# Cross-attention with head size 32: the sums of three tiles of exponentials move to VectorE, and the row maxima are taken in chunks of 512 keys and a rest

## What was changed

With head size 32, VectorE adds the exponentials of tiles 9, 10 and 11 to `sums` after GpSimd's last addition (`join`), and TensorE no longer multiplies these tiles with the column of ones; it does so for tile 12 and for `sums`, and waits for VectorE's third addition before `sums`. The row maxima are taken in three chunks of 512 keys, a head at a time, and one of 66 keys for four heads at once, as with head size 8: 26 jobs instead of 32 of 402 keys. Four jobs instead of eight are taken early.

```diff
--- before.py
+++ after.py
@@ -1007,19 +1007,12 @@
 
     chunks = cuts(S, BANK)
     REST = 66
-    if small:
-        max_jobs = [(qt, (hh,), c) for c in range(3) for qt in range(QT) for hh in range(HG)]
-        max_jobs += [(qt, tuple(range(HG)), 3) for qt in range(QT)]
-    else:
-        max_jobs = [(qt, (hh,), c) for c in range(4) for qt in range(QT) for hh in range(HG)]
-
-    MW = -(-S // 4) + -(-S // 4) % 2
-    max_cols = [(chunks[c][0], BANK) if c < 3 else (S - REST, REST) for c in range(4)] if small else \
-        [(min(c * MW, S - MW), MW) for c in range(4)]
+    max_jobs = [(qt, (hh,), c) for c in range(3) for qt in range(QT) for hh in range(HG)]
+    max_jobs += [(qt, tuple(range(HG)), 3) for qt in range(QT)]
     NM = len(max_jobs)
 
 
-    EARLY, MAX_SLOTS = 6 if small else 8, 10
+    EARLY, MAX_SLOTS = 6 if small else 4, 10
     stacked_before = {0: 0, 8: 1, 16: 2}
 
 
@@ -1045,6 +1038,8 @@
 
     pooled = () if small else tuple(range(9))
     ADDS = len(pooled) - 1
+
+    joined = () if small else (9, 10, 11)
     SOURCE_AFTER = 4
     SUMS = NG - 1 if small else NG
     WRITES = 32 if small else 16
@@ -1149,6 +1144,7 @@
         exped = sem("exp_done")
         pv = sem("pv_done")
         added = sem("exp_added") if pooled else None
+        joined_in = sem("exp_joined") if pooled else None
         sums_used = sem("sums_used") if pooled else None
         y_out = sem("y_out")
         summed = sem("den_summed")
@@ -1450,6 +1446,8 @@
                     act.wait_ge(pv, i + 1)
                     if (kt - ER) % KT in pooled:
                         act.wait_ge(added, all_added(s, kt - ER))
+                    if (kt - ER) % KT in joined:
+                        act.wait_ge(joined_in, len(joined) * (s if kt < ER else s + 1) + joined.index((kt - ER) % KT) + 1)
                     nc.scalar.activation(E[0:n, (k * KT + kt) % ER, :, :], psS[0:n, (k * KT + kt) % SR, :, :],
                                          ACT.Exp, scale=scale).then_inc(exped, 1)
 
@@ -1583,7 +1581,7 @@
 
                     for qt, heads, c in some:
                         slot = take()
-                        a, n = max_cols[c]
+                        a, n = (chunks[c][0], BANK) if c < 3 else (S - REST, REST)
                         for j, hh in enumerate(heads):
                             ins = mm(psA[:, slot, j * n:j * n + n],
                                      QS[0:MAX_AT, slot_q, g if small else 0, hh, qt * P:qt * P + P],
@@ -1690,12 +1688,12 @@
                             score(at.s + 1, k + 1, *at.unit(1)[0:2], 0)
                         if q - 1 not in PAIRS:
                             maxima(at, q)
-                        if pooled and q not in pooled and q > 0:
+                        if pooled and q not in pooled + joined:
                             tile_sums(at, k, q)
                         if at.out and q == OUT_AT == KT - 1:
                             output(at.b - 1)
                         if pooled and q == KT - 1:
-                            pe.wait_ge(added, all_added(at.s, pooled[-1]))
+                            pe.wait_ge(joined_in, len(joined) * (at.s + 2))
                             add_rows(at.g, sums[:, :, :], P).then_inc(sums_used, 1)
                         weigh(at, k, q)
                         if q - 1 in PAIRS:
@@ -1766,6 +1764,8 @@
                 order = Order(dve, vec, LAST)
                 clear = Order(dve, cleared)
                 nc.vector.sem_inc(inverted, 1)
+                if joined:
+                    nc.vector.sem_inc(joined_in, len(joined))
                 if small:
                     clear.link(nc.vector.memset(KS[MAX_AT:P, :, :, :].bitcast(F32), 1.0))
                     clear.link(nc.vector.memset(QS[:, :, :, :, :].bitcast(F32), 0.0))
@@ -1808,7 +1808,7 @@
 
                     for qt, heads, c in some:
                         job = ring.take()
-                        n = max_cols[c][1]
+                        n = BANK if c < 3 else REST
                         dve.wait_ge(full[job[0]], filled(job))
                         src = psA[:, job[0], 0:len(heads) * n].rearrange("p (h n) -> p h n", n=n)
                         nc.vector.tensor_reduce(maxima[:, qt, heads[0]:heads[0] + len(heads), c], src, AX.X,
@@ -1832,6 +1832,17 @@
                         nc.vector.tensor_copy(QS[MAX_AT:MAX_AT + 2, slot_q, g if small else 0, h:h + per, :],
                                               psA[MAX_AT:MAX_AT + 2, job[0], :].rearrange("p (h q) -> p h q", h=per)
                                               ).then_inc(free[job[0]], 1)
+
+                def join(at, k, kt):
+
+                    n, i = kts[kt][1], joined.index(kt)
+                    dve.wait_ge(exped, SR + KT * at.s + kt + 1)
+                    if i == 0:
+                        dve.wait_ge(added, all_added(at.s, pooled[-1]))
+                    else:
+                        dve.wait_ge(joined_in, len(joined) * (at.s + 1) + i)
+                    nc.vector.tensor_tensor(sums[0:n, :, :], sums[0:n, :, :], E[0:n, (k * KT + kt) % ER, :, :],
+                                            ALU.add).then_inc(joined_in, 1)
 
                 def invert(b):
 
@@ -1880,6 +1891,8 @@
                         if at.next_step and q == ROWS_AT:
                             place_maxima(at.unit(1)[1], (k + 1) % NG)
                         take_maxima([max_jobs[j] for j in maxima_of(at, q)[1]])
+                        if q - 1 in joined:
+                            join(at, k, q - 1)
                         if at.units and q == KEYS_AT[0]:
                             keys_low(at.u, 0)
                         if at.units and q == Q_AT:
```

## What the kernel has to compute

```python
q = jnp.einsum('bsc,hcd->bhsd', xn, wq)
k = jnp.einsum('btc,hcd->bhtd', yn, wk)
v = jnp.einsum('btc,hcd->bhtd', yn, wv)
a = jax.nn.softmax(jnp.einsum('bhsd,bhtd->bhst', q, k) * D ** (-0.5), axis=-1)
o = jnp.einsum('bhst,bhtd->bhsd', a, v)
o = o.transpose(0, 2, 1, 3).reshape(x.shape[0], x.shape[1], H * D)
x_out = x + o @ li1_w + li1_b
```

## Where the time went without the edit

| | before |
|---|---|
| time, median of 3 runs | 6024.69 us (6023.4 to 6027.13) |
| time of the profiled execution | 6022.2 us, its span 6020.5 us |
| TensorE busy | 4861.6 us (81%) |
| VectorE busy | 3911.8 us (65%) |
| ScalarE busy | 2703.9 us (45%) |
| GpSimd busy | 1901.5 us (32%) |
| stretch 3300 to 5500 us: TensorE, VectorE, ScalarE, GpSimd busy | 2004.7, 1403.8, 1110.3, 1306.7 us of 2200 |
| granted TensorE clock in that stretch | 0.97 |

### Its profile

How to read it: one execution, slowest core, us unless ns; L and a number is a source line. 1 busy time by engine, 2 the same in 40 slices (tenths; PEclk the granted TensorE clock), 3 DMA queues, 4 the chain that set the end, 5 groups by cost and what they waited for, 6 DMA issues and landing times. The chain is left out here.

```text
span 6020.5 us, 116856 instructions
## 1 busy us (share of the span) xinstructions
PE 4861.6 (81%) x39915; PEld 3075.0 (51%) x39915; DVE 3911.8 (65%) x8597; ACT 2703.9 (45%) x3488; POOL 1901.5 (32%) x1318
## 2 busy tenths in 40 slices
PE   5986999999999954169985599999999999997432
PEld 3653555555555543146653366655656666555212
DVE  5765877787877735656654566666666666663458
ACT  2442555555555522135442255555545555554220
POOL 1220000000000022224541266665656666564000
PEclk9996999999999966579987699999999999998765
DMA  1112121212121102177730333333433343331000
GB/s 59 59 41 69 41 70 36 70 36 70 36 70 36 33 4 54 34 161 164 164 84 1 80 100 100 99 97 97 104 95 98 99 101 101 99 98 34 4 0 14
DMA packets 318127, 423.19 MB, mean 70 GB/s; under 512 B 95110, under 2 KB 196363, under 8 KB 315531
## 3 DMA queue, kind: packets, MB, share of 16 engines
q1 hardware_dynamic: 316298, 409.38, 27.8%
q10 hardware_dynamic: 1280, 6.56, 0.4%
HBM read 160.55 MB, written 97.80 MB: 43 GB/s over the span
## 5 line engine op out<-in xcount | busy, mean ns | idle before, releaser
L1814 DVE TENSOR_REDUCE c_maxima<-c_psA 128x1 f32<-128x402 f32 (+2 forms) x3712 | 2101.8, 613 | 741.7 <-PE c_psA L1588 701.0
L1453 ACT ACTIVATE YT<-c_psS 128x1024 f32<-128x1024 f32 (+1 forms) x1664 | 1634.2, 1022 | 1335.7 <-PE c_psS L1618 682.7
L1588 PE MATMUL c_psA<-c_KS,c_QS 96*128 96x402 f32 (+2 forms) x4096 | 1274.1, 392 | 135.6 <-DVE c_KP L1791 57.3
L1369 POOL TENSOR_TENSOR c_sums<-c_sums,YT 128x1024 f32<-128x1024 f32 x448 | 1063.2, 2373 | 95.8 <-POOL c_sums L1369 76.3
L1588 PEld LDWEIGHTS c_psA<-c_KS,c_QS 96*128 96x128 f32 x4096 | 690.4, 191 | 606.1 <-issue 271.4
L1631 PE MATMUL c_psO<-YT,XO 128*32 128x256 f32 (+1 forms) x9984 | 771.5, 389 | 2.2 <-ACT YT L1453 1.8
L1618 PE MATMUL c_psS<-c_QS,c_KS 98*128 98x256 f32 (+1 forms) x3328 | 500.9, 288 | 13.8 <-issue 12.2
L1614 PE MATMUL c_psS<-c_QS,c_KS 98*128 98x512 f32 (+1 forms) x1664 | 495.5, 410 | 8.9 <-issue 8.6
L1618 PEld LDWEIGHTS c_psS<-c_QS,c_KS 98*128 98x128 f32 (+1 forms) x3328 | 446.9, 186 | 77.9 <-issue 61.7
L1631 PEld LDWEIGHTS c_psO<-YT,XO 128*32 128x32 f32 (+1 forms) x9984 | 234.7, 108 | 318.1 <-issue 204.4
L879 DVE TENSOR_REDUCE a_neg_max<-a_psA 128x2 f32<-128x512 f32 (+1 forms) x448 | 283.6, 686 | 114.9 <-PE a_psA L677 113.9
(11 more groups left out here) (288 smaller groups left out, 6082.2 us busy)
## 6 DMA issues: line engine op xcount, KB each, us to landing
c_KS<-c_KP SPq DMA_DIRECT2D x1536, 64.0 KB, 2.0
c_KS<-c_KP SPq DMA_DIRECT2D x768, 72.1 KB, 2.1
c_KS<-c_k_parts SPq DMA_DIRECT2D x48, 800.5 KB, 11.0
c_k_parts<-c_KP SPq DMA_DIRECT2D x16, 1601.0 KB
a_KS<-a_k_parts SPq DMA_DIRECT2D x48, 512.0 KB
a_QS<-a_q_parts SPq DMA_DIRECT2D x48, 512.0 KB
c_QS<-c_q_parts SPq DMA_DIRECT2D x192, 128.0 KB
c_q_parts<-c_QP SPq DMA_DIRECT2D x80, 256.0 KB
```

The source lines that it names most:

```text
L1369: nc.gpsimd.tensor_tensor(sums[:, :, :], before, E[:, (k * KT + q) % ER, :, :], ALU.add).then_inc(added, 1)
L1453: nc.scalar.activation(E[0:n, (k * KT + kt) % ER, :, :], psS[0:n, (k * KT + kt) % SR, :, :], ACT.Exp, scale=scale).then_inc(exped, 1)
L1588: ins = mm(psA[:, slot, j * n:j * n + n], QS[0:MAX_AT, slot_q, g if small else 0, hh, qt * P:qt * P + P], KS[0:MAX_AT, slot_k, g if small ...
L1814: nc.vector.tensor_reduce(maxima[:, qt, heads[0]:heads[0] + len(heads), c], src, AX.X, ALU.max).then_inc(free[job[0]], 1)
```

## A guess before measuring

TensorE was taken to bound most of the step, with VectorE and TensorE alternating near its end. Net 2.1 - 0.5 = 1.6 us a step, by 64 steps 100 us, on 6024.7: about 6125; predicted 6122 us, range 6020 to 6185.

## Timing with the edit

New time over old: 1.0445, so slower.

The changed kernel takes 6295.58 us (median of 4 runs, 6291.35 to 6299.76), the kernel before beside it 6025.91 us: a ratio of 1.0445 (95% interval 1.043 to 1.0461), 270 us slower.

A forecast was written before the change was run, and what follows sets the result against it.

The forecast's parts named there:

- VectorE's chain from the parting to the sums: End of each step on VectorE: parting, four maxima, two casts and three additions take 8.0 us instead of 5.9.
- Half a microsecond saved ahead of the parting: TensorE before the maxima are parted: only tile 9's row sums, 0.46 us a step, are saved there.
- 1.6 us a step, 100 us: Net loss in head size 32: 2.1 - 0.5 = 1.6 us a step, by 64 steps 100 us.
- TensorE's waiting taken as time alone: TensorE near the step's end: the matmul of the sums waits for VectorE's third addition, 8.0 us instead of 5.9.
- GpSimd's sums not in the way: Before VectorE's additions: GpSimd's sums were claimed not to be in the way; no size given.
- The additions absorbed in VectorE's idle time: Strongest way to the other side: TensorE keeps the whole 1.4 us a step, about 5937 us; faster 0.17.

## Looking back

### Why the direction was right and the size wrong

**The main cause.** VectorE's three additions stand between its last maxima, and TensorE may multiply the sums only after the third. From the parting of the maxima VectorE is busy for 7.8 us, TensorE runs out of work and waits 1.07 us and 2.34 us, and after the wait its granted clock is 0.50 (1.2 GHz) for about 8 us of a step of 37. Without additions the kernel took 5986.9 us, with one 6002.7 us, with three 6295.6 us, and with three, while TensorE multiplied zeros in its waits and its clock stayed at 1.00, 6157.5 us. Of the 270 us, 138 us are thus given back by keeping the clock up (6295.6 - 6157.5). The other 131 us (6157.5 - 6026.4) are two things: the longer path at full clock, net of the 39.5 us that the new maxima chunks gained, and what the zeros themselves cost. The zeros cost an estimated 27 us: in the first step of each batch TensorE has other work ahead of the product of the sums, and the zeros hold that product back by 1.8 us, 15 times. By that estimate the lost clock costs about 165 us and the longer path about 104.

One plain step of three kernels, by the starts of three instructions on the path (us):

| part of the step | before | after, zeros in the waits | after |
|---|---|---|---|
| parting of the maxima to product of the sums | 5.92 | 7.80 | 7.79 |
| product of the sums to first maxima matmul | 2.04 | 2.06 | 3.74 |
| first maxima matmul to parting | 23.79 | 23.96 | 25.64 |
| sum | 31.75 | 33.82 | 37.17 |

Not every step grows by as much. From the first product of the sums to the last, 63 steps on, a step took 32.74 us on average before, 34.83 us with the zeros and 37.13 us after.

**VectorE's chain from the parting to the sums: right.** The prediction summed the parting, four maxima, two casts and three additions to 8.0 us and saw 2.1 us more than before. It measured 7.79 us, 1.9 us more. Two errors cancel in part: by the starts of the instructions the additions took 3.64 us where 3.45 us had been summed (1.22 us for one instead of 1.15, and the gaps between instructions), and the four maxima 2.41 us where 2.74 us had been summed.

**Half a microsecond saved ahead of the parting: wrong.** The prediction took the 0.46 us of tile 9's row sums off the stretch from the first maxima matmul to the parting, and held that the maxima leave TensorE about as many columns. That is so over a whole step. But with four early jobs instead of eight more of them lie in this stretch: 20 matmuls of 512 and 8 of 66 columns are 10,768 columns, where 24 of 402 were 9,648. With the zeros in the waits, at full clock, the stretch took 23.96 us, 0.2 us more than before instead of 0.5 us less; with the new maxima alone, and tile 9 still on TensorE, it was 24.35 us.

**1.6 us a step, 100 us: near the price at full clock, by errors that cancel.** With the clock kept up the kernel is 131 us longer than before, about 104 us without the estimated cost of the zeros. But a plain step is 2.07 us longer (33.82 - 31.75) instead of 1.6. That the total comes near is luck: the step that ends in the first product of the sums of a batch, which the prediction did not price apart, grew by only about 0.7 us by the same estimate (typically 35.15 us before and 37.65 us with the zeros, of which 1.8 us are theirs).

**TensorE's waiting taken as time alone: the step that failed.** The prediction saw that TensorE would wait near the end of the step, and counted only the wait. It left TensorE's work behind the wait at the price that it had at a clock of 0.99. It ran at 0.50 there: the product of the sums took 1.08 instead of 0.62 us, and this plain step grew by another 3.35 us (37.17 - 33.82), an average one by 2.30 us (37.13 - 34.83). Over the kernel that was at least 138 us, more than half of the loss. It put the time outside the range: with the clock kept up the kernel took 6157.5 us, inside it.

The Trainium skill, in "TensorE: Matmul & The Clock Gate", section "What's actually happening", says that the throttled clock is the default state and that activity releases it. The trace agrees: 0.99 in this stage before the change, where TensorE hardly waited, 0.50 behind a wait of 2.34 us, and 1.00 where products with zeros filled the waits.

**GpSimd's sums not in the way: right.** VectorE's first addition, which needs GpSimd's last, started with no idle time before it (0.0 us from 3400 to 5600 us). Over the whole execution it waited for GpSimd once, 23.5 us in the last step.

**The additions absorbed in VectorE's idle time (the prediction's way to a faster kernel): did not happen.** VectorE was idle in the stage for a third of the time, but not in the 7.8 us from the parting to the product of the sums.

Whether the additions could stand elsewhere in VectorE's order, so that they end earlier, was not tried.

### What to carry to other kernels

Work moved to a half-idle engine is free only where that engine is idle: sum its program order between the two hand-overs that bound the stretch, and compare the sum with what the other engine has to do meanwhile. If the sum makes TensorE wait, price the wait twice, once as time and once as the work behind it at half the clock. How long a wait must be for that was not found: in a plain step, waits of 0.43 us (one addition) or 0.66 us (additions of 2 columns) left the clock of the stage at 0.99 and 1.00, and waits of 1.07 and 2.34 us close together halved it. A cheap test of the second price is to put products with zeros into the wait. Here that made the kernel 138 us faster, though still 131 us slower than before the change; it is a test and no cure, and where TensorE would not have waited the zeros cost time.

### What the runs showed of the hardware

VectorE's addition of two operands in SBUF took 1.22 us as a rule, but 2.18 us where GpSimd multiplied in SBUF at the same time. That happened to the first addition of 15 steps, the first of each batch from the second on. Timeline of the changed kernel, at the start of a batch:

```profile
4036.08 1.27 POOL L1332 TENSOR_TENSOR c_Y<-c_Y,c_spread 128x512 f32<-128x512 f32 x1 [4.48 <-DVE c_max_parts L1823]
4036.25 2.18 DVE L1844 TENSOR_TENSOR c_sums<-c_sums,YT 128x1024 f32<-128x1024 f32 x1
...
4037.69 1.87 POOL L1332 TENSOR_TENSOR c_Y<-c_Y,c_spread 128x512 f32<-128x512 f32 x1 [0.34 <-POOL c_Y L1332]
```

GpSimd's first product ended at 4037.35, and 1.22 us later it is 4038.57; VectorE's addition ended at 4038.43. GpSimd's second product, begun while VectorE added, took 1.87 us instead of 1.27 us. So each ran about as if it had waited for the other to end. The Trainium skill states this in "SBUF — State Buffer", section "SBUF: two separate sides": a VectorE operation with two inputs in SBUF and a GpSimd operation that reads SBUF exclude each other for a whole instruction. The trace agrees within 0.15 us.
